# Three accumulator banks shared by side jobs and row maximum fills, by a table, and VectorE's side work placed by half steps

### What does this kernel compute?

```python
xn = group_norm(x, gn_w, gn_b)                       # 32 groups
qkv = jnp.einsum('oc,bchw->bohw', qkv_w, xn) + qkv_b[None, :, None, None]
q, k, v = jnp.split(qkv, 3, axis=1)                  # each b, 4 heads, 64, 1024
attn = jnp.einsum('bhdm,bhdn->bhmn', q, k) / math.sqrt(head_dim)
attn = jax.nn.softmax(attn, axis=-1)
out = jnp.einsum('bhmn,bhdn->bhdm', attn, v).reshape(b, c, h, w)
x = x + jnp.einsum('oc,bchw->bohw', proj_w, out) + proj_b[None, :, None, None]
...
pooled = x.mean(axis=(2, 3))
rw = jax.nn.sigmoid(pooled @ router_w.T + router_b)
out = jax.nn.relu(_bn(_cond_conv(x, w1, rw, 1, 0), g1, b1, m1, v1))      # 256 -> 64, 1x1
out = jax.nn.relu(_bn(_cond_conv(out, w2, rw, 1, 1), g2, b2, m2, v2))    # 64 -> 64, 3x3
out = _bn(_cond_conv(out, w3, rw, 1, 0), g3, b3, m3, v3)                 # 64 -> 256, 1x1
return jax.nn.relu(out + x)
```

### What was edited?

The banks MS (two) and SB become one tensor R of three banks. `BANK_OF` gives every side job its bank and `FILL_BANKS` gives every step the two banks of its fill; for each bank TensorE keeps the last tenant and waits for that tenant's reader alone. `EARLY` names side jobs that come before the fill of their step. VectorE's table `WORK` is by half steps: an entry of an even number stands between the two row maximum reads of a step, one of an odd number behind the second, and a low part of Q or K is now placed by single heads (`low`, with number 2f + a) where it was placed as a pair. Some entries of the other tables move: group norm work on GpSimd from steps 5 and 6 to 7 and 8, expert products and mixes two to a step, the loads of the next images.

```diff
-PLACES = {0: [("qk", 0, 6)], 2: [("proj", -1, 0)], 3: [("row", 0, 1)], 4: [("gna", 1, 0)], 5: [("gnb", 1, 0)], 6: [("proj", -1, 1)],
-          7: [("qk", 0, 7)], 8: [("proj", -1, 2)], 9: [("proj", -1, 3)], 10: [("router", -1, 0)], 11: [("row", 0, 2)],
-          12: [("qk", 1, 0)], 15: [("qk", 1, 1)], 16: [("qk", 1, 2)], 17: [("v", 1, 0)], 18: [("v", 1, 1)],
-          19: [("row", 0, 3), ("v", 1, 2)], 21: [("v", 1, 3)], 22: [("qk", 1, 3)], 24: [("v", 1, 4)], 25: [("v", 1, 5)],
-          26: [("v", 1, 6)], 27: [("row", 1, 0)], 28: [("v", 1, 7)], 29: [("qk", 1, 4)], 31: [("qk", 1, 5)]}
-HALVES = {2: [("z", 0, 0)], 3: [("z", 0, 1)], 4: [("conv1", -1, 0)], 5: [("conv2a", -1, 0), ("conv2", -1, 0), ("z", 0, 2)],
+PLACES = {2: [("proj", -1, 0)], 3: [("row", 0, 1)], 4: [("gna", 1, 0)], 6: [("proj", -1, 1)], 7: [("qk", 0, 7), ("gnb", 1, 0)],
+          8: [("proj", -1, 2)], 9: [("proj", -1, 3)], 10: [("router", -1, 0)], 11: [("row", 0, 2)], 13: [("qk", 1, 0)],
+          15: [("qk", 1, 1), ("qk", 1, 2)], 17: [("v", 1, 0)], 18: [("v", 1, 1)], 21: [("v", 1, 3)], 22: [("qk", 1, 3)],
+          24: [("v", 1, 4)], 25: [("v", 1, 5)], 26: [("v", 1, 6)], 27: [("row", 1, 0)], 28: [("v", 1, 7)], 29: [("qk", 1, 4)]}
+HALVES = {3: [("z", 0, 0)], 4: [("z", 0, 1), ("conv1", -1, 0)], 5: [("conv2a", -1, 0), ("conv2", -1, 0), ("z", 0, 2)],
           6: [("conv3", -1, 0), ("conv3", -1, 1)], 7: [("conv3", -1, 2), ("conv3", -1, 3), ("z", 0, 3)]}
+BANK_OF = {"qk": (1, 1, 2, 1, 2, 2, 2, 0), "v": (0, 2, 0, 1, 0, 1, 1, 2), "row": (1, 2, 1, 1), "proj": (2, 0, 1, 1), "gna": (2,),
+           "gnb": (1,), "router": (1,), "conv1": (0,), "conv2": (2,), "z": (0, 2, 0, 1), "conv3": (1, 2, 2, 0)}
+FILL_BANKS = ((0, 1), (0, 1), (0, 1), (0, 1), (0, 1), (2, 0), (1, 2), (1, 2), (2, 0), (0, 2), (0, 2), (0, 2), (2, 1), (2, 0), (0, 2), (0, 2),
+              (2, 0), (2, 1), (0, 1), (2, 1), (1, 2), (2, 0), (0, 2), (0, 2), (1, 2), (2, 0), (0, 2), (0, 2), (1, 0), (0, 1), (0, 1), (0, 1))
+EARLY = {0: [("qk", 0, 6)], 19: [("row", 0, 3), ("v", 1, 2)], 31: [("qk", 1, 5)]}
...
-WORK = {0: [("qk", 0, 6)], 2: [("proj", -1, 0)], 3: [("stats", 1, 0), ("row", 0, 1), ("stats", 1, 1), ("gna", 1, 0)],
-        5: [("gnb", 1, 0), ("recip", -1, 3)], 6: [("proj", -1, 1)], 7: [("qk", 0, 7)], 8: [("proj", -1, 2)], 9: [("proj", -1, 3)],
-        10: [("router", -1, 0), ("gates", -1, 0)], 11: [("row", 0, 2)], 14: [("qk", 1, 0)], 15: [("qk", 1, 1)], 16: [("qk", 1, 2)],
-        18: [("row", 0, 3)], 19: [("recip", 0, 0)], 22: [("qk", 1, 3), ("recip", 0, 1)],
-        27: [("row", 1, 0), ("recip", 0, 2), ("conv3", -1, 0), ("conv3", -1, 1)], 29: [("qk", 1, 4)],
-        31: [("qk", 1, 5), ("conv3", -1, 2), ("conv3", -1, 3)]}
-ACT_WORK = {7: [("normal", 1, 0)], 9: [("normal", 1, 1)], 10: [("product", -1, 0), ("product", -1, 1)], 13: [("product", -1, 2)],
-            14: [("product", -1, 3)], 15: [("product", -1, 4)], 16: [("product", -1, 5)], 18: [("product", -1, 6), ("product", -1, 7)]}
-POOL_WORK = {5: [("deviations", 1, 0)], 6: [("affine", 1, 0)], 9: [("norm", -1, 3), ("split", 1, 0)],
-             11: [("gates", -1, 0), ("split", 1, 1), ("mix", -1, 1)], 14: [("mix", -1, 2)], 15: [("mix", -1, 3)], 16: [("mix", -1, 4)],
-             17: [("mix", -1, 5)], 18: [("mix", -1, 6), ("mix", -1, 7)], 23: [("norm", 0, 0)], 25: [("norm", 0, 1)], 31: [("norm", 0, 2)]}
-LOADS = {9: [("xin", 2, 0)], 14: [("xin", 2, 1), ("v1", 0, 0)], 17: [("xin", 2, 2)], 21: [("h", -1, 0)], 28: [("xin", 2, 3)]}
+WORK = {1: [("low", 0, 12)], 3: [("low", 0, 13)], 5: [("proj", -1, 0), ("stats", 1, 0)],
+        7: [("stats", 1, 1), ("recip", -1, 3), ("row", 0, 1)], 8: [("gna", 1, 0)], 13: [("proj", -1, 1)],
+        15: [("gnb", 1, 0), ("low", 0, 14), ("low", 0, 15)], 17: [("proj", -1, 2)], 19: [("proj", -1, 3)], 21: [("router", -1, 0)],
+        22: [("gates", -1, 0), ("row", 0, 2)], 27: [("low", 1, 0)], 29: [("low", 1, 1)],
+        31: [("low", 1, 2), ("low", 1, 3), ("low", 1, 4), ("low", 1, 5)], 37: [("row", 0, 3)], 38: [("recip", 0, 0)],
+        46: [("low", 1, 6), ("low", 1, 7)], 52: [("recip", 0, 1)], 53: [("recip", 0, 2), ("row", 1, 0)],
+        55: [("conv3", -1, 0), ("conv3", -1, 1)], 59: [("low", 1, 8), ("low", 1, 9)], 61: [("low", 1, 10)], 62: [("low", 1, 11)],
+        63: [("conv3", -1, 2), ("conv3", -1, 3)]}
+ACT_WORK = {7: [("normal", 1, 0)], 9: [("normal", 1, 1)], 10: [("product", -1, 0), ("product", -1, 1)],
+            13: [("product", -1, 2), ("product", -1, 3)], 15: [("product", -1, 4), ("product", -1, 5)],
+            18: [("product", -1, 6), ("product", -1, 7)]}
+POOL_WORK = {7: [("deviations", 1, 0)], 8: [("affine", 1, 0), ("norm", -1, 3)],
+             11: [("split", 1, 0), ("gates", -1, 0), ("split", 1, 1), ("mix", -1, 1)], 13: [("mix", -1, 2), ("mix", -1, 3)],
+             16: [("mix", -1, 4), ("mix", -1, 5)], 18: [("mix", -1, 6), ("mix", -1, 7)], 23: [("norm", 0, 0)], 28: [("norm", 0, 1)],
+             31: [("norm", 0, 2)]}
+LOADS = {3: [("v1", 0, 0)], 14: [("xin", 2, 0)], 16: [("xin", 2, 1)], 19: [("xin", 2, 2), ("xin", 2, 3)], 22: [("h", -1, 0)]}
...
-        MS = pb("MS", [P, 2, HALF])
         PV = pb("PV", [P, HALF])
-        SB = pb("SB", [P, HALF])
+        R = pb("R", [P, 3, HALF])
...
+        def side(kind, f):
+            return BANK_OF["conv2" if kind == "conv2a" else kind][f]
+        def fill_bank(b, m, nh):
+            return FILL_BANKS[(8 * b + m - 8 - AHEAD) % STEPS][nh]
+        def tenants(i, first, last):
+            users = []
+            for n in range(STEPS):
+                users += [(side(kind, f), (kind, i + di, f)) for kind, di, f in jobs_of(EARLY, n, first, last)]
+                users += [(fill_bank(b, m, nh), ("fill", of, 16 * b + 2 * m + nh)) for of, b, m in fills_at(i, n, first, last) for nh in range(NH)]
+                users += [(side(kind, f), (kind, i + di, f)) for kind, di, f in jobs_of(PLACES, n, first, last)]
+                if n % BATCH == BATCH - 1:
+                    users += [(side(kind, f), (kind, i + di, f)) for kind, di, f in jobs_of(HALVES, n // BATCH, first, last)]
+            return users
...
+            def released(kind, i, f):
+                if kind == "fill":
+                    pe.wait_ge(max_read, 64 * i + f + 1)
+                else:
+                    pe.wait_ge(read[kind], done(kind, i, f))
+            def job(kind, i, f, before, bank, at_end=False):
+                for tenant in before:
+                    released(*tenant)
...
-            def max_fill(i, b, m, lent):
-                for kind, of, f in lent:
-                    pe.wait_ge(read[kind], done(kind, of, f))
+            def max_fill(i, b, m, before):
                 p, hf = b // NH, b % NH
                 h = 2 * p + m // QT
                 if m == 0:
...
                         pe.wait_ge(dup_loaded[f], 32 * i + 32)
                 q0 = hf * HALF + m % QT * P
                 for nh in range(NH):
-                    pe.wait_ge(max_read, 2 * (32 * i + 8 * b + m) - 1 + nh)
-                    nc.tensor.matmul(MS[:, nh, :], Q1[:, h, q0:q0 + P], K1[:, h, px(nh)], start=True, stop=True).then_inc(max_filled, 1)
+                    released(*before[nh])
+                    nc.tensor.matmul(R[:, fill_bank(b, m, nh), :], Q1[:, h, q0:q0 + P], K1[:, h, px(nh)], start=True, stop=True).then_inc(max_filled, 1)
...
-                held, lent = [("qk", 0, 5)], []
+                held = {0: ("fill", 0, 2 * FIRST_PAIRS - 2), 1: ("fill", 0, 2 * FIRST_PAIRS - 1), 2: ("qk", 0, 5)}
                 if not first:
-                    ended = [j for j in all_jobs() if not (isinstance(i, int) and i == 1 and j[1] < 0)]
-                    held = [(kind, i - 1 + di, f) for kind, di, f in ended if not borrows(kind, f)][-1:]
-                    lent = [(kind, i - 1 + di, f) for kind, di, f in HALVES.get(TURNS - 1, []) if (kind, di, f) in ended and borrows(kind, f)]
+                    held.update(tenants(i - 1, isinstance(i, int) and i == 1, False))
+                def side_job(kind, di, f):
+                    job(kind, i + di, f, [] if kind == "conv2" else [held[side(kind, f)]], R[:, side(kind, f), :])
+                    held[side(kind, f)] = (kind, i + di, f)
                 for n in range(STEPS):
                     if n + 2 < STEPS:
                         scores(i, n + 2)
                     elif not last:
                         scores(i + 1, n + 2 - STEPS)
-                    for at in fills_at(i, n, first, last):
-                        max_fill(*at, lent)
-                        lent = []
-                        fills = 2 * (32 * at[0] + 8 * at[1] + at[2] + 1)
+                    for kind, di, f in jobs_of(EARLY, n, first, last):
+                        side_job(kind, di, f)
+                    for of, b, m in fills_at(i, n, first, last):
+                        max_fill(of, b, m, [held[fill_bank(b, m, nh)] for nh in range(NH)])
+                        for nh in range(NH):
```

(105 more changed lines are left out.)

5 lines of the change are left out of this document (removed).

### Where does the old version spend its time?

How to read it: one execution, slowest core, us unless ns; L and a number is a source line. 1 busy time by engine, 2 the same in 40 slices (tenths; PEclk the granted TensorE clock), 3 DMA queues, 4 the chain that set the end, 5 groups by cost and what they waited for, 6 DMA issues and landing times.

```text
span 1988.5 us, 28909 instructions
## 1 busy us (share of the span) xinstructions
PE 1862.3 (94%) x8332; PEld 1064.5 (54%) x8332; DVE 1044.4 (53%) x1820; ACT 1081.5 (54%) x1501; POOL 1437.8 (72%) x829
## 2 busy tenths in 40 slices
PE   6999999999999999999999999999999999999986
PEld 5565555555555555555555555555555555555542
DVE  6646465454644646555464554546446464554524
ACT  4455646456465555646555465564655556455452
POOL 3767868677686876868768587776868868687582
PEclk9999999999999999999999999999999999999998
DMA  3111423323232132422314233132331324223133
GB/s 113 38 44 54 124 70 102 81 59 107 78 107 86 57 90 77 120 77 72 100 46 128 69 97 85 57 108 74 106 84 49 102 79 118 80 61 87 50 121 95
DMA packets 96673, 166.72 MB, mean 84 GB/s; under 512 B 26112, under 2 KB 26880, under 8 KB 96640
## 3 DMA queue, kind: packets, MB, share of 16 engines
q1 hardware_dynamic: 96640, 166.31, 29.4%
HBM read 97.41 MB, written 17.04 MB: 58 GB/s over the span
## 4 chain that ended last, share of the span: by engine, by line
PE 76%; issue 7%; DVE 7%; ACT 5%; POOL 3%; DVEq 0%; DMA 0%; ACTq 0%; SPq 0%; POOLq 0%
PE PV L765 21%; PE SB L605 13%; PE MS L729 10%; PE S L747 9%; PE S L750 8%; PE SB L650 5%; PE SB L689 4%; DVE mx L972 3%; POOL psum_p L579 2%; PE SB L698 1%; DVE K L1009 1%; PE MS L642 1%; ACT Q L859 1%; ACT hpad L887 1%; DVE y L1031 1%
## 5 line engine op out<-in xcount | busy, mean ns | idle before, releaser
L579 POOL TENSOR_TENSOR psum_p<-psum_p,prob 128x1024 f32<-128x1024 f32 x384 | 915.9, 2385 | 296.7 <-ACT prob L844 281.5
L972 DVE TENSOR_REDUCE mx<-MS 128x1 f32<-128x512 f32 x1006 | 648.1, 686 | 560.6 <-PE MS L729 555.3
L844 ACT ACTIVATE prob<-S 128x1024 f32<-128x1024 f32 x512 | 517.6, 1021 | 318.4 <-PE S L750 314.9
L765 PE MATMUL PV<-prob,V 128*64 128x512 f32 x2048 | 468.1, 599 | 0.0
L747 PE MATMUL S<-Q,K 128*128 128x512 f32 x1024 | 448.9, 438 | 10.0 <-ACT prob L844 9.0
L750 PE MATMUL S<-Q,K 128*128 128x512 f32 x1024 | 404.2, 395 | 2.4 <-DMA Q<-mrow 2.4
L729 PE MATMUL MS<-K,Q 128*128 128x512 f32 x1006 | 344.5, 410 | 52.1 <-DVE mx L972 26.7
L765 PEld LDWEIGHTS PV<-prob,V 128*64 128x64 f32 x2048 | 135.6, 137 | 256.0 <-issue 233.1
L747 PEld LDWEIGHTS S<-Q,K 128*128 128x128 f32 x1024 | 193.2, 189 | 139.8 <-issue 91.6
L729 PEld LDWEIGHTS MS<-K,Q 128*128 128x128 f32 x1006 | 186.7, 188 | 151.9 <-DVE mx L972 83.3
L750 PEld LDWEIGHTS S<-Q,K 128*128 128x128 f32 x1024 | 193.9, 189 | 46.2 <-issue 14.3
(11 more groups left out here) (161 smaller groups left out, 1773.3 us busy)
## 6 DMA issues: line engine op xcount, KB each, us to landing
ex<-in_experts_dram SPq DMA_DIRECT2D x122, 352.0 KB, 3.3
xin<-in_x_dram SPq DMA_DIRECT2D x64, 256.0 KB, 3.4
K<-K SPq DMA_DIRECT2D x128, 128.0 KB, 2.3
Q<-Q SPq DMA_DIRECT2D x128, 128.0 KB, 2.2
x<-in_x_dram SPq DMA_DIRECT2D x64, 256.0 KB, 3.7
rz<-z_dram SPq DMA_DIRECT2D x126, 128.0 KB, 2.9
out_dram<-y SPq DMA_DIRECT2D x63, 256.0 KB, 2.6
V<-v_next SPq DMA_DIRECT2D x16, 512.0 KB, 4.8
```

The lines of the kernel that those rows point to most:

```text
L579: nc.gpsimd.tensor_tensor(acc, first_in, prob[:, s % PBUF, :, :], ALU.add).then_inc(add_done, 1)
L765: last = nc.tensor.matmul(PV[own(a), :], V[:, b // NH, kt, a * D:a * D + D], prob[:, s % PBUF, a, :], start=(kt == 0), stop=(kt == KT - 1))
L844: nc.scalar.activation(prob[:, s % PBUF, :, :], S[:, s % 2, :, :], ACT.Exp, scale=D ** -0.5).then_inc(exp_done, 1)
L972: nc.vector.reduce_max(mx[:, b % 2, nh, m:m + 1], MS[:, nh, :], AX.X).then_inc(max_read, 1)
```

### What were the times without the change?

| what | value |
|---|---|
| time, median of 3 runs | 1991.81 us (1990.38 to 1991.87) |
| time of the profiled execution | 1990.32 us |
| its span | 1988.5 us |
| TensorE busy | 1862.3 us, 94% |
| GpSimd busy | 1437.8 us, 72% |
| ScalarE busy | 1081.5 us, 54% |
| VectorE busy | 1044.4 us, 53% |
| chain that ended last: TensorE, issue, VectorE, ScalarE, GpSimd | 76%, 7%, 7%, 5%, 3% |
| granted TensorE clock, 90 to 1900 us | 1.00 |

### What was predicted before the run?

TensorE was taken as the bound. Waits of 4.0 us an image go and 1.5 come in, net 2.5 us over 15 images, 37.5 us, giving 1954 us, between 1930 and 1984 us in 8 cases of 10.

### What happened to the run time?

Run time went down by 4.0%.

| | before | after |
|---|---|---|
| time, median of 4 runs | 1991.33 us | 1912.43 us (1910.21 to 1913.64) |
| ratio, 95% interval | | 0.9603 (0.9586 to 0.9620) |
| time and span of the profiled execution | 1990.32 and 1988.5 us | 1913.63 and 1911.8 us |
| from one image's first PV matmul to the next's | 121.03 us | 115.46 us |

The account below looks back on a forecast made before the run.

Parts of the forecast that it names:

- TensorE as the bound: Whole kernel: TensorE sets the time, busy for 94% of the span, and the change leaves its matmuls as they are.
- The waits that should go: TensorE's waits for a bank or score tile, middle stretch: 40 of 64.7 us go, 47 us scaled, 4.0 us an image.
- the side jobs: Side jobs' waits for the one SB bank: 17 of 20.9 us go, as the next job mostly gets another bank.
- The z copy and conv3 waits of the fills: Fills' waits for the z copy and the conv3 result that borrowed MS: 13 of 15.4 us go.
- the fills' waits for VectorE's row maxima: Half of 18.5 us, 9, goes, by three banks and VectorE side work between the two reads of a step.
- The score waits for the exponential: Scores' waits on the exponential, middle stretch: 1 us goes.
- What comes in: Dense stretch around the first Q and K jobs: some 0.4 us waits stay or appear, 1.5 us an image.
- The low parts between the row maxima: On VectorE every low part of Q and K stands between two row maxima and waits for ScalarE first.
- The scale from idle column to time: TensorE's waits cost more than the idle column says, 1.10 us where 0.94 is shown; scaled by 1.17.
- The moved entries of ScalarE and GpSimd: Moved side work of ScalarE and GpSimd should change nothing.
- The strongest way to the other side: Each of 16 low halves an image delays a fill by 0.35 us: 5.6 us in against 4.0, about 2016 us; slower: chance 0.10.

### Why was the prediction right and wrong?

The forecast was 1954 us, between 1930 and 1984; measured were 1912.4 us against 1991.3. The direction was right, the size was not quite half of the real one: 2.5 us an image were forecast, 4.0 that go less 1.5 that come in, and 5.57 came.

**TensorE as the bound, its matmuls unchanged: right.** It runs the same 8332 matmuls before and after, and the gain is time in which it no longer stands.

**The waits that should go, 40 us of 64.7 in the middle stretch, 4.0 us of time an image: the step that failed most.** About 57 of the 64.7 us went, 4.8 us an image in the idle column where the forecast had 3.4. For the side jobs the count was right: 17 of 20.9 us were to go, and 16.9 went. The z copy and conv3 waits of the fills were put at 13 of 15.4 us gone; none is left. The big miss is the fills' waits for VectorE's row maxima: half of 18.5 us was to go, and at the places where they stood none is left. The score waits for the exponential were to fall by 1 us of 6.0 and went altogether. The forecast had the reason wrong too. It gave the fills' gain to the round of three banks and to side work between the two reads. But with the three banks in the order of before, and a table made for it, 12.0 us of row maximum waits and 5.1 us of exponential waits stayed; with the new order on the old banks both were gone. The wait at the end of an image went by the Q job in front of the fill: without jobs in front it is back with 0.8 us. The one at step 2 went by the finer places of VectorE's work: with whole steps it is back with 0.7 us.

**What comes in, 1.5 us an image: too much.** The new waits in the trace after are 4.4 us before a projection and 2.9 us before the fill of step 21, in 12.4 images: 0.6 us an image in the idle column, about 0.8 us of time. Everything that TensorE waits for in an image of the repeated part, left over and new together, shows as 1.15 us. The low parts between the row maxima were thought of as a delay for the fills. On balance the finer places help: with VectorE's side work put back to whole steps, only its second reciprocal left in its new place, the kernel took 1924.2 us, 12 us more.

**The scale from idle column to time, 1.17: too small.** The idle column lost 5.48 - 1.15 = 4.33 us an image, the period 5.57 us, a factor of 1.29. The scale came from one wait before a single matmul. A wait between the two fills of a pair is merged into the pair's length, as in this row of the kernel before, where a pair takes 0.62 us undisturbed:

```profile
1010.04 1.10 PE L729 MATMUL MS<-K,Q 128*128 128x512 f32 x2 [0.86 <-DVE mx L972]
```

Such waits count as busy time: with the same matmuls it fell from 1862.3 to 1846.7 us.

**The moved entries of ScalarE and GpSimd should change nothing: wrong.** With these entries and the loads put back in the changed kernel it took 2007.8 us, and with only the one late normalisation mended 1980.6 us: GpSimd stood 4.23 us an image for the gnb sum, which it did not in the kernel before, and TensorE then 3.04 us for GpSimd at the projection. Without these entries 68 of the 79 us are lost. Whether they gain anything by themselves was not tried.

**The strongest way to the other side, 2016 us by delayed reads, did not come.** No wait of a fill for a Q or K low part shows in the trace after. It is a real danger all the same: the same three banks with this table (one entry moved) in the order of before took 2025.6 us, with fills waiting up to 1.4 us for a low part of Q.

**The main cause of the measured 78.9 us** is that TensorE's waits for an accumulator bank or a score tile went from 5.48 to 1.15 us an image in the idle column, and that took the three shared banks and the new order of work together. The banks alone, with a table made for the old order, gave 22 us (1968.1 us, 0.9888). The new order alone, on the old banks, gave 28 us (1962.1 us, 0.9854). The remaining 29 or so came only with both, mostly in the dense stretch of steps 11 to 17: it takes 26.46 us before, 26.46 with the banks alone, 26.57 with the order alone and 24.35 with both. With either one alone a V job still stood 1.0 us for the low part of Q and another 0.5 us for the row copy. The kernel with the order alone also differs from the changed one in two places: gnb is at step 5 and one Q job is a step later. Within the order, the four side jobs put in front of their fills bear 49 us (1961.1 us without them): 1.96 us an image at the seam of two images, where they run while the fill's bank is still being read, and 1.41 us at step 19, where the row job behind the fill found its own bank just filled, so that a fitting table might win it back. The finer places of VectorE's work bear 12 us. These parts overlap and do not add up.

The Trainium skill, page "PSUM — Partial Sum Buffer", section "PSUM bank collisions raise a hardware error", says that a matmul's write and another engine's read must be kept apart by bank and group of 32 partitions, not by address. The kernel before and after keep them apart by whole banks, and all the bank waits above are of that kind; no run here shows an overlap.

What stays open: how much of the 49 us of the early jobs a bank table made for late jobs would win back, and which of the moved GpSimd entries and loads matter; neither was tried.

### What carries over to other kernels?

Where the bounding engine waits for buffers that other engines read, count tenants and readers, not buffers: a third bank shared by all helps as far as each job finds its bank read when its turn comes, so places and bank table have to be made together. Here each was worth under 30 us without the other, both together 79, and a table made for another order cost 35. Put a short job in front of a matmul whose bank is still being read, rather than behind it. When one job moves, move the work of every engine in its chain with it: an in-order engine that reaches a wait 4 or 16 us early pays it back on the bounding engine a few steps later.

### What did the runs show of the hardware?

**A wait of 3 us cost more than itself in most images, by the clock.** In the kernel with the side entries of before (and the normalisation at step 28) the stretches around TensorE's wait of 3.04 us read as follows: stretch, its length, busy time of TensorE, weight loads, VectorE, ScalarE and GpSimd, granted clock, DMA share and GB/s.

```profile
1022.00:1029.00 7.00, 7.00 (x33) 3.86 (x32) 3.56 (x7) 4.39 (x5) 3.61 (x6) 1.00 0.16 37
1029.00:1033.00 4.00, 0.96 (x5) 0.48 (x3) 1.29 (x2) 1.89 (x3) 4.00 (x4) 0.87 0.00 0
1033.00:1037.00 4.00, 4.00 (x6) 1.84 (x7) 0.28 (x1) 0.00 (x0) 4.00 (x2) 0.50 0.00 0
1037.00:1041.00 4.00, 4.00 (x12) 2.58 (x11) 1.91 (x5) 2.58 (x3) 1.80 (x2) 0.77 0.00 0
1041.00:1050.00 9.00, 9.00 (x45) 5.23 (x44) 3.92 (x11) 4.96 (x7) 6.61 (x5) 1.00 0.13 36
```

The same wait (3.03 us) two images later in the same execution, with the projection at 1275.66 us:

```profile
1271.70:1275.70 4.00, 0.97 (x5) 0.47 (x4) 1.29 (x2) 1.93 (x3) 4.00 (x4) 1.00 0.00 0
1275.70:1279.70 4.00, 4.00 (x12) 2.30 (x13) 1.65 (x4) 1.11 (x2) 4.00 (x2) 1.00 0.00 0
```

In the first image the granted clock was 1.00 (2.4 GHz) ahead of the wait, fell before the wait ended (0.87 over the stretch that holds it) and was 0.50 (1.2 GHz) in the 4 us behind it; in the second it stayed at 1.00 throughout. At the low level the scores start 0.43 us apart (1036.90 and 1037.33 us) where they start 0.23 us apart elsewhere. The Trainium skill, page "TensorE: Matmul & The Clock Gate", section "Wait — 56ns, not 53.3ns?", gives 426.7 ns from start to start for 512 columns at the low level and about 215.7 ns at the high one; the trace agrees on the first, and its 0.23 us is a little above the second. Steps 8 and 9, 5.92 us together in the changed kernel, took 9.2 us in the four of fourteen images where the clock stayed up, so 3.3 us for the wait alone, and 10.8 to 12.1 us in the ten where it fell. In the mean they grew by 4.77 us an image, and from the pair of fills at 1029.27 us to the projection are 3.66 us, where 0.47 is usual, a loss of 3.19; so about 1.6 us came behind the wait. The mean granted clock of the run was 0.983 against 0.993 after the change, and its periods vary from 118.98 to 122.07 us, where those of the changed kernel lie between 115.37 and 115.48. In the kernel before, whose waits in the middle stretch show at most 1.0 us each, the granted clock is 1.00 from 90 to 1900 us. In the kernel with the old banks in the new order, whose longest wait there was 2.3 us, the mean was 0.980: the clock was 0.57 over the 4 us behind that wait, and 16 PV matmuls took 5.35 us where they take 3.65. In the kernel where TensorE waited 1.7 to 2.2 us for the copy of the hidden rows, it fell behind that wait in four images of the middle stretch (0.57 from 1076 to 1080 us); those took 120.0 to 120.3 us, the others there 118.2 to 118.7 us.

**An in-order queue passed one engine's lateness on to another.** One reciprocal taken four steps earlier on VectorE put a copy on the DMA queue behind its transfers, and TensorE stood 1.7 to 2.2 us an image for that copy; with the reciprocal back in place 39 us were regained (1963.6 against 1924.2 us), 2.6 us an image, nearly all at steps 23 and 24.
